# Output projection: two matmuls of 256 columns in place of one of 512

## The edit

Each matmul of the output projection is issued as two, with the same stationary operand, for columns 0 to 255 and 256 to 511 of the moving operand and of the bank. The order of the three terms is kept, and the two halves alternate. The first matmul of the product alone carries `start`; both matmuls of the last term carry `stop`. `product` stays as it is for keys, queries and values.

```diff
+            def halved_product(out, left_hi, left_lo, right_hi, right_lo):
+
+                for n in range(KD):
+                    for left, right, of_three in ((left_hi, right_hi, 0), (left_hi, right_lo, 1), (left_lo, right_hi, 2)):
+                        for half in (slice(0, D // 2), slice(D // 2, D)):
+                            last = pe.matmul(out[:, half], left(n), right(n, half), start=(n == 0 and of_three == 0 and half.start == 0),
+                                             stop=(n == KD - 1 and of_three == 2), skip_group_check=True)
+                return last
...
-                        product(b[:], lambda m: att_parts(c, m, mode)[0][:, rows], lambda m: att_parts(c, m, mode)[1][:, rows],
-                                lambda m: whi["o"][:, m, :], lambda m: wlo["o"][:, m, :]).then_inc(product_done, 1)
+                        halved_product(b, lambda m: att_parts(c, m, mode)[0][:, rows], lambda m: att_parts(c, m, mode)[1][:, rows],
+                                       lambda m, half: whi["o"][:, m, half], lambda m, half: wlo["o"][:, m, half]).then_inc(product_done, 1)
```

## The program it belongs to

```python
def _L0_attn_ref(x, proj_mat, Wq, bq, Wk, bk, Wv, bv, Wo, bo):
    q = (x @ Wq.T + bq).reshape(Bv, Lv, N_HEAD, D_HEAD)
    k = (x @ Wk.T + bk).reshape(Bv, Lv, N_HEAD, D_HEAD)
    v = (x @ Wv.T + bv).reshape(Bv, Lv, N_HEAD, D_HEAD)
    q_prime = _fourier_kernel(q, proj_mat)
    k_prime = _fourier_kernel(k, proj_mat)
    kv = jnp.einsum('blhm,blhd->bhmd', k_prime, v)
    out = jnp.einsum('blhm,bhmd->blhd', q_prime, kv)
    out = out.reshape(Bv, Lv, D_MODEL)
    return out @ Wo.T + bo
...
x = _layernorm(x + _L0_attn_ref(...), axis=-1)
x = _layernorm(x + _L0_xattn_ref(...), axis=-1)
x = _layernorm(x + _L0_ffn_ref(...), axis=-1)
```

## Where the time went without the edit

| | before |
|---|---|
| Time, median of 3 | 1602.75 us (1602.13 to 1602.78) |
| Span of the profiled execution | 1601.4 us |
| TensorE matmuls (PE) | 1555.8 us busy, 97%, 11,188 instructions |
| TensorE weight loads (PEld) | 1114.9 us busy, 70%, 11,188 instructions |
| VectorE (DVE) | 1183.0 us, 74% |
| ScalarE (ACT) | 1117.6 us, 70% |
| GpSimd (POOL) | 710.4 us, 44% |
| `wo` matmuls of L523, 512 columns | 256, mean duration 391 ns in the largest group (212) |
| `wo` weight loads of L523, 128 x 128 | mean duration 188 ns |
| Transposes of 128 x 128 (L1220) | mean duration 274 ns |

### Profiler output for the unedited kernel

One profiled execution on the slowest core, in us unless ns is written; L12 is line 12 of the kernel. 1 busy time (PEld: TensorE's weight loads), 2 busy tenths in 40 slices (PEclk: granted clock), 3 DMA queues, 4 the chain that ended last, 5 costly groups with the idle time before them and its releaser, 6 DMA issues. The chain is left out here.

```text
span 1601.4 us, 29746 instructions
## 1 busy us (share of the span) xinstructions
PE 1555.8 (97%) x11188; PEld 1114.9 (70%) x11188; DVE 1183.0 (74%) x1849; ACT 1117.6 (70%) x1450; POOL 710.4 (44%) x633
## 2 busy tenths in 40 slices
PE   8999999999999999999999999998799999999996
PEld 6756766676676677667667766755578887888884
DVE  5677577668757776875776687898687777777776
ACT  5797678778677776866877786788256565665664
POOL 4233124203403410440341053563288888898885
PEclk9999999999999999999999999999999999999998
DMA  5101102201200220220022022002612222222211
GB/s 176 54 27 41 41 1 80 80 2 54 97 9 2 80 79 2 80 79 1 2 79 80 1 80 80 28 27 62 159 60 82 90 71 81 72 93 72 79 41 66
DMA packets 49176, 95.77 MB, mean 60 GB/s; under 512 B 3552, under 2 KB 3872, under 8 KB 49056
## 3 DMA queue, kind: packets, MB, share of 16 engines
q1 hardware_dynamic: 39776, 76.67, 15.5%
q10 hardware_dynamic: 9280, 17.31, 3.0%
HBM read 60.38 MB, written 33.59 MB: 59 GB/s over the span
## 5 line engine op out<-in xcount | busy, mean ns | idle before, releaser
L793 DVE SCALAR_TENSOR_TENSOR feat<-feat,phases 128x1024 f32<-128x1024 f32 x256 | 301.0, 1217 | 176.6 <-ACT feat L683 176.3
L683 ACT ACTIVATE feat<-phases 128x1024 f32<-128x1024 f32 x256 | 248.3, 1023 | 110.4 <-PE phases L533 95.5
L690 ACT ACTIVATE feat<-feat 128x1024 f32<-128x1024 f32 x256 | 266.0, 1058 | 30.2 <-DVE feat L793 25.5
L396 POOL TENSOR_TENSOR xt_hi<-xt_raw,singles 128x512 fp32r<-128x512 f32 x60 | 68.4, 1170 | 480.7 <-PE bank L525 448.6
L696 ACT ACTIVATE feat<-feat 128x1024 f32<-128x1024 f32 x256 | 258.2, 1050 | 30.0 <-DVE feat L800 29.9
L800 DVE TENSOR_SCALAR feat<-feat 128x1024 int32<-128x1024 int32 x256 | 188.9, 767 | 15.3 <-ACT feat L690 15.0
L418 POOL TENSOR_TENSOR res<-res,bo_all 128x512 f32<-128x512 f32 x60 | 72.4, 1230 | 206.0 <-DMA res<-x 205.8
L621 PE MATMUL kv_sum<-feat,kv_cols 128*32 128x512 f32 x1024 | 123.1, 598 | 1.7 <-issue 1.7
L595 PE MATMUL kv_sum<-feat,v 128*32 128x256 f32 x2048 | 123.8, 382 | 0.0
L523 PE MATMUL bank<-xt_hi,win_hi 128*128 128x512 f32 x256 | 108.3, 423 | 7.9 <-DVE win_lo L745 7.9
L1305 ACT ACTIVATE xs<-xs,shift,rstd 128x512 f32<-128x512 f32 x96 | 71.5, 807 | 63.4 <-POOL shift L1168 63.3
(11 more groups left out here) (219 smaller groups left out, 3602.9 us busy)
## 6 DMA issues: line engine op xcount, KB each, us to landing
normed<-res SPq DMA_DIRECT2D x32, 513.0 KB, 4.6
xt_raw<-xT SPq DMA_DIRECT2D x15, 1024.0 KB, 7.1
res<-x SPq DMA_DIRECT2D x30, 512.0 KB, 4.3
xs<-normed SPq DMA_DIRECT2D x24, 513.0 KB, 3.8
out<-xs ACTq DMA_DIRECT2D x24, 512.0 KB, 2.8
feat<-normed SPq DMA_DIRECT2D x8, 513.0 KB, 3.8
out<-feat ACTq DMA_DIRECT2D x8, 512.0 KB, 2.8
xt_raw<-ctx SPq DMA_DIRECT2D x8, 256.0 KB, 3.5
```

Source lines behind the costliest of these rows:

```text
L683: act.activation(feat[2 * (w % 2) + p][:, 0, :], phases[:, 2 * p:2 * p + 2, :].rearrange("p h n -> p (h n)"), ACT.Identity, bias=ROUND).th ...
L690: act.activation(f[:, 1, :], f[:, 0, :], ACT.Sin, scale=-TWO_PI).then_inc(sin_done, 1)
L793: dve.scalar_tensor_tensor(f[:, 0, :], f[:, 0, :], ROUND, phases[:, 2 * p:2 * p + 2, :].rearrange("p h n -> p (h n)"), ALU.subtract, ALU.s ...
```

## On the chip

New time over old: 1.0087, so slower.

| | before | changed |
|---|---|---|
| Time, median | 1602.76 us (1602.13 to 1603.91, 4 runs) | 1617.82 us (1617.13 to 1618.17, 4 runs) |
| Ratio | | 1.0087, 95% interval 1.0075 to 1.0099 |
| Span of the profiled execution | 1601.4 us | 1616.0 us |

The kernel became 15.06 us slower. These lines of the page of the changed kernel answer to the table of before: 768 more matmuls and 768 more loads, none of them shared, on engines that otherwise do the same work.

The account below looks back on a forecast made before the run. The prediction took TensorE to bound the kernel where the change acts; its single term, 8 us for 768 pairs, added to the kernel before (1602.76 us), gave 1611 us, 8 times in 10 between 1602 and 1629.

Parts of the forecast that it names:

- TensorE bounds the first stage and passes on what is added: From 120 to 500 us TensorE is busy for all 380 us, so nearly every nanosecond the projection gains or loses reaches the end.
- loads are not shared: In the output projection each added half matmul brings its own weight load: 768 more matmul starts and 768 more loads.
- a pair costs 230 to 244 ns: In the output projection a half takes 115 to 122 ns, a pair 3 to 17 ns more than now; 2 to 13 us.
- the load might hide whole and a half cost the 110 ns of a transpose: Output projection, strongest faster case: a pair takes 220 ns instead of 227, ending near 1598 us; faster had chance 0.08.
- The slow rival: In the output projection the halves' loads outlast their streams, 131 ns each, giving 27 us; no chance of its own given.
- the sum had one term: The whole forecast difference was the 768 pairs of the output projection, 2 to 13 us, taken as 8 us.

## Review

### Why the prediction was right in sign and range and too low

**The main cause.** The kernel became 15.06 us slower (1602.76 to 1617.82 us) for two reasons, both on TensorE. Each of 768 pairs of half matmuls takes 240 ns where one whole matmul took 227, 9.6 us in the trace. And the 192 TensorE instructions that this adds to each pass of the batch loop put the jump back exactly where a sequential instruction fetch is due; the jump then takes 4.5 to 4.8 us instead of 3.3 to 3.9, and TensorE stands still for longer at each of six jumps, 6.2 us more in all. The second cause was taken away alone: with 96 idle instructions more in a pass and the halves kept, the kernel took 1611.69 us. It was also brought about alone: with whole matmuls and 192 idle instructions in a pass, 1609.51 us against 1603.2 for the kernel before on that chip.

**That TensorE bounds the first stage and passes on what is added: right.** 9.6 and 6.2 us were added, and the span grew by 14.6; about 1.1 us came back as shorter waits of TensorE for VectorE to read its banks (3.3 us before, 2.1 with the change).

**That loads are not shared: right.** 11,956 loads for 11,956 matmuls; the second half loads the weights that the first half has just used.

**That a pair costs 230 to 244 ns: right in size, by a wrong account.** The prediction took a half to be set by the load behind it: 0.01 us after a start, 0.10 to 0.11 for the load, a few ns more. A kernel cut at column 384 instead of 256 (1647.6 us) shows the load's cycle by itself: a matmul of 128 columns, too short to cover a load, lasts 108 ns. So the load was sized right. A half of 256 columns lasts 120, so its load is hidden. What sets it is its own columns and a fixed part: 512 columns take 227 ns and 256 take 120, so a column costs 107 / 256 = 0.418 ns (2.4 GHz, the level of the granted clock of 1.00 there, is 0.417) and each matmul a further 13 ns. The pair pays 13 ns twice. Halving 227 to 113.5, as the prediction did, halves that fixed part too. The split into columns and a fixed part is worked out from these two widths; 384 columns took 178 ns where it gives 173, and no run shows what the 13 ns are.

By the Trainium skill, "TensorE: Matmul & The Clock Gate", section "LDWEIGHTS (loading the stationary operand)", a load takes its number of columns over 1.2, 107 ns for 128; the 108 ns measured agree. The same page's section "Back-to-back issue gap" has columns over 2.4 plus 2.5 ns for the isolated gap of a single matmul, 109 ns for 256 and 216 for 512, and for a stream of loads and matmuls about 81 ns a matmul at 128 columns and 131 at 512. Here, with a load for each matmul, 128, 256 and 512 columns took 108, 120 and 227 ns, and the measurement decides.

**That the load might hide whole and a half cost the 110 ns of a transpose: wrong in its price.** The load does hide, yet the half costs 120 and not 110, so the faster outcome was not to be had. The slow rival, a load longer than its stream by enough to make a half cost 131 ns, is refuted by the 120 ns of a half and the 108 of a load.

**The step that failed: the sum had one term.** The prediction put 8 us for the pairs as the whole difference; they cost 9.6. Left out was what 192 more instructions do to the loop's end, 6.2 us. That the time still fell inside the range of 1602 to 1629 us is luck: the pairs' own 2 to 13 us would have ended at 1616, under the 1617.8 measured, and the room above came from the slow rival that did not hold. The profile before had the signs: a branch that takes 3.3 to 3.9 us each time it jumps, hidden only by the matmuls still queued when it starts, eight of a feature product and the twelve of a query product, of which the last starts 3.35 us after the branch does. There was next to nothing to spare: two of the six jumps were hidden wholly, and four already showed 0.3 to 0.6 us. What the branch gains TensorE loses: at the third jump 0.99 us more of branch came with 1.05 us more of distance.

Why the branch grew can be followed in the instruction queue's packets of 16 KB. Before, one packet starts about 1.0 us (twice 1.6) after the branch's start and takes 0.88 to 1.3 us. With the change a sequential one starts first, 0.07 to 0.33 us behind the branch, and the one about 1.0 us behind it then takes 2.0 to 2.1 us; the branch ends a microsecond later. With 96 instructions more or less in a pass the sequential packet is fetched well ahead, and the branch takes 3.3 to 3.9 us again. So among these loops the place of the branch on the grid of 256 instructions decides, and not the length: passes of 2,351, 2,447 and 2,639 instructions are cheap, and 2,543 is dear with either kind of matmul. That the second packet waits for the first at a shared resource is the likely reading; no run here shows it.

A much shorter loop is another matter. The kernel before has a second loop on TensorE, of 1,189 profiled instructions a pass. Its one jump back takes 237 ns, no instruction packet comes within 7 us of it, and the matmuls around it stay 0.23 us apart:

```profile
L1258 PEldq COMPARE_BRANCH  x2: 83/160/237, 1332.3 to 1442.1; - x2
```

So what the long loop pays at its jump, with or without the change, is most likely the fetch of instructions that are no longer at hand. No run changed the length enough to test that, or to show where between 1,189 and 2,351 it begins.

The Trainium skill, "Runtime: NRT & Kernel Launch", section "🔬 Instruction fetch mechanics", says that instructions come in blocks of 16 KiB, 256 of them, fetched sequentially, and that a taken branch to a page that isn't at hand waits for a fetch. The trace agrees: 16,384 bytes a packet, one about every 256 instructions, and 3.3 us at least for each jump against 83 ns for the branch that falls through. The section calls the crossing of a block boundary "mostly hidden". Inside the pass that holds here, where whole matmuls stay 227 ns apart with 192 more instructions, but not where the crossing meets the jump, which cost about a microsecond each time.

What stays open: of the 6.3 us that the whole matmuls with 192 idle instructions cost, the distances at the jumps explain 4.4. The loop as a whole grew by 4.5 (969.3 to 973.8 us from its start to its last branch), so the other 2 us lie outside it, and runs of the kernel before alone range from 1601.9 to 1605.2 us; what they are was not followed.

### What to carry to other kernels

Do not cut a matmul of 512 columns in two for nothing: where TensorE was the bound here, each further matmul cost 13 ns besides its columns. By an estimate from the same figures (0.418 ns a column and 13 ns, set equal to the load's 108), under about 230 columns the load of 128 x 128 fp32r weights takes over; only 128 columns were measured below that. Where a long loop's branch shows in the trace with microseconds, count the instructions of a pass from branch to branch and look at where the instruction fetches fall: an edit that changes the count can win or lose a microsecond a pass, and idle instructions, 96 a pass here, can move the branch off the fetch. The loop of 1,189 instructions a pass had no such cost here. Before crediting a difference of some tenths of a per cent to the edit itself, compare the distances across the jumps.

### What the runs showed of the hardware

- A taken branch of TensorE's sequencer over a loop of 2,351 to 2,639 profiled instructions took 3.3 us at best, over one of 1,189 instructions 0.24 us; the branch that falls through took 83 ns. Queued matmuls go on meanwhile, here for 3.35 us until the last one's start.
- Where a sequential 16 KB instruction fetch started 0.07 to 0.50 us behind the branch's start, the fetch after it took 1.8 to 2.3 us instead of 0.9 to 1.4, and the branch 4.2 to 4.85 us. With the cut at column 384 it started from 0.11 us ahead of the branch to 0.63 behind, and they took 1.5 to 2.2 and 3.9 to 4.9 us.
- 1,344 added wait instructions on a satisfied semaphore, over seven passes, left the matmuls at 227 ns apart; half of them left the time at a ratio of 1.0000.
- fp32r matmuls with a 128 x 128 load each: 227 ns for 512 columns, 178 for 384, 120 for 256, 108 for 128, the last set by the load.
